# GLA sandwich layer on 8 cores: hidden stores on GpSimd's queue, a 2+2+2 split of the down product, and a second pass of four tiles per step

## What was changed

1. The stores of the first pass (`save_hidden`) are issued on GpSimd's queue, in the order of the steps, and no longer on ScalarE's.
2. The down product takes column blocks 0 and 1 for group 0 alone (32 steps), the same for group 1 alone (32 steps), and blocks 2 and 3 for both (32 steps): 96 steps where there were 112, with the same 2,048 matmuls. 32 tiles of w_down, not 48, are stored and read again, and 12, not 16, are made early. The PSUM banks, semaphore counts, evacuations and statistics follow.
3. Group 1's second pass takes four tiles per step in 16 steps, not two in 32: two ahead of the step's matmuls, two after the second block of tokens; ScalarE copies out the second two at the end of its step. Group 0's stays at two.

```diff
@@ -90,8 +90,8 @@
 STEPS_GU = gate_up_order()
 NGU = len(STEPS_GU)
-DN1, DNJ, LAST = NGU + 48, NGU + 96, NGU + 106
-NSTEP = NGU + 112
+LAST, NSTEP = NGU + 90, NGU + 96
+RATE = [2, 4]
 
 def unit_table():
@@ -143,7 +143,7 @@
     count, last, turn = {"a": 0, "v": 0, "t": 0}, {}, [0]
     sums = iter([(kind, i) for kind in "gud" for i in range(64)])
     sums_left = {"g": 64, "u": 64, "d": 64}
-    JOB, COPY, EARLY = 3.0, 0.76, list(range(8)) + list(range(10, 48, 5))
+    JOB, COPY, EARLY = 3.0, 0.76, list(range(6)) + list(range(8, 32, 4))
     def add_job(what, entry, eng, slots):
         count[eng] += 1
@@ -205,8 +205,8 @@
             else:
                 break
             n += 1
-    for s in range(112):
-        at_step.append(add(("d", s % 48 if s < 96 else s - 48), NGU + s, (0, 1, 2, 7)))
+    for s in range(96):
+        at_step.append(add(("d", s % 32 if s < 64 else s - 32), NGU + s, (0, 1, 2, 7)))
     ns, nl, ne = [0] * RING, [0] * RING, [0] * 8
     for j in jobs:
         if j.early:
@@ -337,9 +337,10 @@
         self.free = [self.spare, self.M] + self.A
         self.b_bc, self.b_q = base
         self.t_load = last + 2
-        self.had = [last + LEAD[n - 2] + q for q in range(2 * nq)]
+        self.rate = RATE[n - 2]
+        self.had = [last + LEAD[n - 2] + q for q in range(4 * nq // self.rate)]
         self.t_abs = [None] * nq
-        self.t_max = [None] + [self.had[2 * j + 1] + 1 for j in range(1, nq)]
+        self.t_max = [None] + [self.had[(4 * j + 3) // self.rate] + 1 for j in range(1, nq)]
         self.t_fold = max(self.t_max[-1], STEP_SUM[2]) + 1
         self.t_col = self.t_fold + (3 if n == 2 else 2)
         self.t_bc = self.t_fold + (5 if n == 2 else 3)
@@ -377,11 +378,24 @@
         for x in XF[2:]:
             if s in x.had:
                 unit["second", x.n - 2, s - x.had[0]] = u
-                u += 2
+                u += x.rate
     return first, saves, unit
 
 FIRST_AT, SAVE_AT, HB = pass_table()
+N_HB = HB["second", 1, 15] + RATE[1]
+
+
+def bank_half(b, g):
+
+    return (0, 0, 1, 0, 1 - g, 1 - g)[b]
+
+
+def done_banks(b):
+
+    return (0, 4, 8, 12, 16, 24)[b]
+
+
 assert XF[0].t_end <= 0 and XF[1].t_end < FIRST_1 and STEP_SUM[1] > XF[1].t_bc + 2
 DOWN_FIRST = STEP_SUM[2] + 4 < XF[2].t_col
 assert DOWN_FIRST or XF[2].t_bc + 2 < STEP_SUM[2] and STEP_SUM[2] + 4 < NGU
@@ -612,7 +626,7 @@
             return s_gu, UNITS[step][-1][0] + 1
         d = step - NGU
         if d % 16 == 15:
-            return s_dnb, (d // 16 + 1) * 4
+            return s_dnb, done_banks(d // 16 + 1)
         assert step < LAST
         return s_dn, d // 16 * 15 + d % 16 + 1
@@ -1019,12 +1033,13 @@
             t.matmul(out=ps[4 + u % 3][:, 0:512], lhsT=hpm_t[:, 0:128], rhs=P2[g][:, oc, :],
                      start=True, stop=True).then_inc(s_hb, 1)
-        def second_pass(g, h):
-            t.wait_ge(s_hld[h // 4], 16 * (g + 1))
-            for i in range(2):
+        def second_pass(g, h, part):
+            rate = XF[2 + g].rate
+            t.wait_ge(s_hld[rate * h // 8], 16 * (g + 1))
+            for i in range(2 * part, 2 * part + 2):
                 u = HB["second", g, h] + i
                 t.wait_ge(s_hbe, u - 2)
-                t.matmul(out=ps[4 + u % 3][:, 0:512], lhsT=hk_t, rhs=P2[g][:, 2 * h + i, :],
+                t.matmul(out=ps[4 + u % 3][:, 0:512], lhsT=hk_t, rhs=P2[g][:, rate * h + i, :],
                          start=True, stop=True).then_inc(s_hb, 1)
         def max_transposes(x):
@@ -1055,7 +1070,7 @@
                 if step in x.had and x.n < 2:
                     hadamard_quad(x, step - x.had[0])
                 elif step in x.had:
-                    second_pass(x.n - 2, step - x.had[0])
+                    second_pass(x.n - 2, step - x.had[0], 0)
                 if step == x.t_col:
                     max_transposes(x)
                 if step == x.t_bc:
@@ -1095,17 +1110,21 @@
         def down(step):
             b, k4 = (step - NGU) // 16, (step - NGU) % 16
             wait_tile(ENT_AT[step])
-            if b in (0, 3):
-                t.wait_ge(s_xq, 8 + 16 * (b // 3) + k4 + 1)
-            for g in range(2) if b == 6 else (b // 3,):
+            if b in (0, 2):
+                t.wait_ge(s_xq, 8 + 16 * (b // 2) + k4 + 1)
+            for g in range(2) if b >= 4 else (b // 2,):
                 for tok in range(CPG):
                     if k4 == 0 and b == 0:
                         t.wait_ge(s_gue, NUNIT - 3 + tok)
-                    elif k4 == 0 and b != 3:
-                        t.wait_ge(s_dev, 4 * (0, 0, 1, 2, 2, 3, 4 + g)[b] + tok + 1)
-                    mm = down_part(step, g, tok, tok + 4 * (b in (3, 5) or g and b == 6))
+                    elif k4 == 0 and b == 2:
+                        t.wait_ge(s_hbe, N_HB)
+                    elif k4 == 0:
+                        t.wait_ge(s_dev, 4 * (0, 0, 0, 1, 2 + g, 4 + g)[b] + tok + 1)
+                    mm = down_part(step, g, tok, tok + 4 * bank_half(b, g))
                     if k4 == 15:
                         mm.then_inc(s_dnb, 1)
+                    if tok == 1 and step in XF[3].had:
+                        second_pass(1, step - XF[3].had[0], 1)
             if k4 < 15:
                 mm.then_inc(s_dn, 1)
@@ -1115,7 +1134,7 @@
                     for step in range(LAST, NSTEP):
                         if g == 0 and tok == 0:
                             wait_tile(ENT_AT[step])
-                        mm = down_part(step, g, tok, 4 * g + tok)
+                        mm = down_part(step, g, tok, tok + 4 * bank_half(5, g))
                     mm.then_inc(s_dnb, 1)
         for step in range(WO0 + 4, 0):
@@ -1474,7 +1493,7 @@
         def magnitude(x, j):
             S, w = SLOTS[x.n], written[x.n]
-            v.wait_ge(s_hbe, HB["second", x.n - 2, 2 * j + 1] + 2)
+            v.wait_ge(s_hbe, HB["second", x.n - 2, (4 * j + 3) // x.rate] + x.rate)
             own.need(w.get(x.M))
             for i in ((0, 1) if j == 1 else (j,)):
                 A = x.A[i % 2]
@@ -1559,7 +1578,7 @@
         def final_stats(g, cb, toks):
             for c in toks:
-                v.wait_ge(s_dev, (24 if cb == 3 else g * 12 + 4 * cb) + (4 * g if cb == 3 else 0) + c + 1)
+                v.wait_ge(s_dev, (8 * g + 4 * cb if cb < 2 else 8 * cb + 4 * g) + c + 1)
                 own(v.bn_stats(out=bsty[g][:, c, 6 * cb:6 * cb + 6],
                                in_=y_t[g][c][:, cb * 512:(cb + 1) * 512]))
                 if cb == 3:
@@ -1675,7 +1694,9 @@
                 continue
             d = step - NGU - 17
             if d >= 0 and d % 16 == 0:
-                final_stats(d // 48, d // 16 % 3, range(CPG))
+                b = d // 16
+                for g in range(2) if b == 4 else (b // 2,):
+                    final_stats(g, 2 if b == 4 else b % 2, range(CPG))
         for g in range(NG):
             for c in range(CPG):
                 final_stats(g, 3, (c,))
@@ -1936,17 +1957,13 @@
             s.activation(out=P2[g][:, oc, :], in_=ps[4 + u % 3][:, 0:512],
                          func=AF.Copy).then_inc(s_hbe, 1)
-        def second_out(g, h):
-            for i in range(2):
+        def second_out(g, h, part):
+            rate = XF[2 + g].rate
+            for i in range(2 * part, 2 * part + 2):
                 u = HB["second", g, h] + i
                 s.wait_ge(s_hb, u + 1)
-                s.activation(out=P2[g][:, 2 * h + i, :], in_=ps[4 + u % 3][:, 0:512],
+                s.activation(out=P2[g][:, rate * h + i, :], in_=ps[4 + u % 3][:, 0:512],
                              func=AF.Copy).then_inc(s_hbe, 1)
-
-        def save_hidden(g, q):
-            s.wait_ge(s_hbe, max(HB["first", g, 4 * q + i] for i in range(4)) + 1)
-            s.dma_start(out=hid_d[g][q * 512:(q + 1) * 512, :].rearrange("(j p) f -> p j f", p=128),
-                        in_=P2[g][:, 4 * q:4 * q + 4, :]).then_inc(s_hst[g], 16)
         def absolute(x, j):
             s.wait_ge(s_fw, x.b_fw + j + 1)
@@ -1972,9 +1989,7 @@
                 if step in x.had and x.n < 2:
                     hadamard_out(x, step - x.had[0])
                 elif step in x.had:
-                    second_out(x.n - 2, step - x.had[0])
-            for g, q in SAVE_AT.get(step, ()):
-                save_hidden(g, q)
+                    second_out(x.n - 2, step - x.had[0], 0)
         def beside_last(step):
             for x in XF:
@@ -2015,11 +2030,14 @@
                         s.activation(out=sig_scr[n_gate % 4][:], in_=P2[g][:, STEPS_GU[step][1], :],
                                      func=AF.Sigmoid).then_inc(s_sig, 1)
                         n_gate += 1
-            elif (step - NGU) % 16 == 15 and step < DNJ:
+            elif (step - NGU) % 16 == 15 and step < LAST:
                 b = (step - NGU) // 16
-                for tok in range(CPG):
-                    s.wait_ge(s_dnb, b * 4 + tok + 1)
-                    evacuate(b // 3, tok, b % 3, tok + 4 * (b in (3, 5)))
```

(19 more changed lines are left out.)

## The program it belongs to

```python
def _L0_ffn_ref(hidden_states, w_gate, w_up, w_down):
    def h_bitlinear(x, w):
        xq = act_quant(fwht(x))      # Walsh-Hadamard along the row, then 8 bits by the row's absmax
        wq = weight_quant(w)         # -1, 0, 1 times mean(|w|) of the whole matrix
        return jnp.einsum('bsh,oh->bso', xq, wq)
    gate = h_bitlinear(hidden_states, w_gate)          # 2048 -> 8192
    up = h_bitlinear(hidden_states, w_up)              # 2048 -> 8192
    return h_bitlinear(jax.nn.silu(gate) * up, w_down) # 8192 -> 2048

x = x + _layernorm(_L0_attn_ref(_layernorm(x), ...))   # gated linear attention, D = 2048
x = x + _layernorm(_L0_ffn_ref(_layernorm(x), w_gate, w_up, w_down))
```

## Baseline

| | |
|---|---|
| time, median of 3 runs | 2247.69 us (2241.21 to 2327.21) |
| profiled execution, its own time | 2252.46 us |
| its span (slowest of 8 cores) | 2250.6 us; the cores 2227.7 to 2250.6 us |
| PE busy | 2114.6 us, 94% |
| ACT busy | 1266.1 us, 56% |
| DVE busy | 1067.2 us, 47% |
| POOL busy | 89.3 us, 4% |
| DMA, mean | 254 GB/s; GpSimd's queue 80.88 MB, ScalarE's 47.20 MB |
| store of four hidden tiles, ScalarE's queue | 32 of 512 KB, 22.3 us to landing (median) |
| gate-and-up matmuls (L1080) | 773.5 to 1774.3 us |
| down matmuls (L1088) | 1774.5 to 2239.8 us |

### Profiler output for the unedited kernel

One profiled execution on the slowest core, in us unless ns is written; L12 is line 12 of the kernel. 1 busy time (PEld: TensorE's weight loads), 2 busy tenths in 40 slices (PEclk: granted clock), 3 DMA queues, 4 the chain that ended last, 5 costly groups with the idle time before them and its releaser, 6 DMA issues.

```text
span 2250.6 us, 30730 instructions; the slowest of 8 cores (2227.7 to 2250.6 us)
## 1 busy us (share of the span) xinstructions
PE 2114.6 (94%) x10392; PEld 987.8 (44%) x10392; DVE 1067.2 (47%) x1581; ACT 1266.1 (56%) x1436; POOL 89.3 (4%) x160
## 2 busy tenths in 40 slices
PE   4899999999889898999999999999798999999998
PEld 2444445555444343444444444444343444444443
DVE  4665143455545958344453443342255764740125
ACT  4633664344436588887776665665465586640231
POOL 1000000000000001000000000000001011100000
PEclk9999999999899999999999999999899999999999
DMA  8679799979865289999999999999878799822346
GB/s 290 218 224 271 197 244 252 223 206 226 204 149 186 75 270 324 325 344 334 339 340 331 327 327 328 322 327 293 262 262 293 271 288 330 306 78 75 119 148 224
DMA packets 112437, 571.26 MB, mean 254 GB/s; under 512 B 11741, under 2 KB 28381, under 8 KB 55966
## 3 DMA queue, kind: packets, MB, share of 16 engines
q1 hardware_dynamic: 62574, 441.23, 59.6%
q0 software_dynamic: 16112, 80.88, 15.2%
q10 hardware_dynamic: 33600, 47.20, 6.6%
HBM read 547.37 MB, written 55.57 MB: 268 GB/s over the span
## 4 chain that ended last, share of the span: by engine, by line
PE 77%; DVE 7%; DMA 7%; issue 4%; ACT 4%; DVEq 0%; ACTq 0%; SPq 0%; POOLq 0%
PE ps L1080 35%; PE ps L1088 17%; PE ps L845 4%; PE ps L866 4%; PE ps L950 2%; PE ps L811 2%; PE ps L736 2%; PE ps L823 2%; PE ps L786 2%; DMA tq<-tern_gu 1%; PE ps L1010 1%; DMA wfb<-wut 1%; PE ps L1019 1%; DMA wq_s<-wq 1%; PE ps L1027 1%
## 5 line engine op out<-in xcount | busy, mean ns | idle before, releaser
L1080 PE MATMUL ps<-xq,tq 128*128 128x512 bf16 x4096 | 914.7, 382 | 19.2 <-DMA tq<-tern_gu 14.4
L1080 PEld LDWEIGHTS ps<-xq,tq 128*128 128x128 fp8e4 x4096 | 402.2, 98 | 511.5 <-issue 39.2
L1088 PE MATMUL ps<-tq,P 128*128 128x512 fp8e4 x2048 | 449.7, 380 | 4.6 <-DVE P L1647 2.3
L1890 ACT ACTIVATE wfb<-wfb,small 128x2048 int8<-128x2048 f32 x192 | 383.0, 1999 | 104.2 <-PE ps L1088 46.3
L1691 ACT ACTIVATE wfb<-wfb 128x2048 f32<-128x2048 f32 x173 | 329.7, 1906 | 120.9 <-DMA wfb<-wut 63.6
L1088 PEld LDWEIGHTS ps<-tq,P 128*128 128x128 bf16 x2048 | 200.3, 98 | 247.9 <-issue 8.9
L1429 DVE TENSOR_SCALAR tq<-wfb 128x2048 fp8e4<-128x2048 int8 x176 | 214.7, 1222 | 180.9 <-ACT wfb L1890 90.4
L1647 DVE SCALAR_TENSOR_TENSOR P<-ps,small,P 128x512 f16<-128x512 f32 x128 | 96.0, 751 | 268.1 <-PE ps L1080 267.9
L1936 ACT ACTIVATE P<-ps 128x512 f16<-128x512 f32 x128 | 71.9, 592 | 130.2 <-PE ps L1019 120.8
L2015 ACT ACTIVATE sig_scr<-P 128x512 f16<-128x512 f16 x128 | 75.8, 619 | 93.6 <-DVE P L1640 89.2
L1624 DVE TENSOR_TENSOR P<-P,sig_scr 128x512 f16<-128x512 f16 x128 | 53.6, 419 | 150.3 <-ACT sig_scr L2015 150.3
(11 more groups left out here) (189 smaller groups left out, 1798.2 us busy)
## 6 DMA issues: line engine op xcount, KB each, us to landing
wfb<-wgt SPq DMA_DIRECT2D x128, 1024.0 KB, 10.1
wfb<-wut SPq DMA_DIRECT2D x128, 1024.0 KB, 12.9
wfb<-wdt SPq DMA_DIRECT2D x128, 1024.0 KB, 10.6
hid<-P ACTq DMA_DIRECT2D x32, 512.0 KB, 22.3
P<-hid POOLq DMA_DIRECT2D x16, 1024.0 KB, 10.6
tq<-tern_d ACTq DMA_DIRECT2D x64, 256.0 KB, 2.8
tern_gu<-tq POOLq DMA_DIRECT2D x52, 256.0 KB, 8.2
tq<-tern_gu ACTq DMA_DIRECT2D x52, 256.0 KB, 6.4
```

The costliest lines, as they stand in the source:

```text
L1080: mm = t.matmul(out=ps[k % 4][:, 0:512], lhsT=tq[e.slot][:, j, :], rhs=xq[g][:, j, :], start=(j == 0), stop=(j == 15))
L1088: mm = t.matmul(out=ps[bank][:, 0:512], lhsT=XQ_DST[2 + g][k4][:, kk * 512 + tok * 128: kk * 512 + tok * 128 + 128], rhs=w[:, kk * 512:(kk ...
L1890: s.activation(out=w.bitcast(I8T)[:, 0:D], in_=w, func=AF.Copy, scale=is_col[:, m:m + 1]).then_inc(s_wsc, 1)
```

## Forecast, written ahead of the run

The prediction took TensorE to bound the kernel where the change acts. It summed -9 us (stores' queue), -1 us (bank exchange) and +3 us (new waits) to -7 us: 2240 us, between 2224 and 2257 us.

## On the chip

New time over old: 1.0048, so close to no change.

The changed kernel is slower: 2255.86 us (median) against 2247.06 us for the kernel before, a ratio of 1.0048 with an interval of 1.0033 to 1.0063, so 10.8 us by the ratio. The medians also count some executions in which the cores of one die ran at a lower clock; the ratio leaves them out.

What follows compares the result with a forecast made beforehand.

Steps and rivals of the forecast that it cites:

- The gain from the stores' queue: Gate-and-up ternary copies behind first-pass stores on ScalarE's queue: moving the stores to GpSimd's saves 5 to 14 us.
- The loss in the first 24 steps: Start of the down product: about 25 MB in 16 steps takes 75 us against TensorE's 69; 3 us lost, up to 6.
- ScalarE's sum of 4.16 us a step: Down steps with four second-pass matmuls and a new tile: ScalarE's 2.00 + 2 x 1.08 us stays just under TensorE's 4.31.
- The gain from the new split: Down product: one exchange of PSUM banks less gives 1 us.
- The strongest way to the other side: GpSimd's queue delivers hidden tiles or frees load buffers late, stretching steps 8 to 24 by 1 us or more: about 2262 us.

## Afterwards

### Why the prediction was wrong

I forecast 2240 us, 7 us faster; the kernel became 10.8 us slower by the ratio. The main cause: the change doubled the rate of group 1's second pass and kept the rule by which its reads are issued, so that a read of 1 MB was asked for two steps ahead of its use and not six. Such a read takes about 12 us to land, and TensorE wanted it after 8. TensorE waited 6.6 to 10.7 us for these reads on the eight cores and ran at half its clock for some microseconds behind the longest waits. With the reads issued six steps ahead and all else as changed, the down stage went from 476.1 to 467.7 us and the kernel to 1.0008 (0.9994 to 1.0022) of the time before. With the reads two steps ahead and all else as before, the kernel took 1.0166 (1.0140 to 1.0193) of it.

**The gain from the stores' queue (minus 5 to 14 us, taken as 9) does not exist.** I saw that TensorE waited for ternary copies issued on ScalarE's queue, saw three stores just ahead of one of them on the same queue, and took the order on the queue for the cause. With the stores alone moved to GpSimd's queue the kernel took 1.0001 (0.9985 to 1.0017) of the time before, and the waits stayed at 2.7 to 6.7 us. The DMA engines were full there, whoever issued (core 6): in the kernel before their share was 1.00 from 1560 to 1576 us and 0.98 in the 14 us of the wait itself, in the changed kernel 1.00 from 1560 to 1600 us. That full DMA engines are what these waits of 3 to 8 us come from is argued from this and not tested; that the queue isn't their cause is shown. I had judged the cause by who stands ahead in one queue, with one wait of 14.4 us on one core as its size, though another core showed 5.1 us. The Trainium skill, DMA: Bandwidth & Descriptors, in "Issuing engines are not separate DMA queues", says that DMAs started by different engines end up on the same 16 DMA engines and interleave; the runs agree (1.0001, and 1.0056 against 1.0048 with the stores moved back in the changed kernel). Whether the single 14.4 us wait had to do with the stores stays open: a wait of 14 us was seen on one core in each of two traces with the stores on ScalarE's queue, and in none of the three with them on GpSimd's, but also in none of three others with them on ScalarE's.

**The loss in the first 24 steps (3 us, 6 at most) had the right place and the wrong mechanism.** I reckoned with bytes: 25 MB in 16 steps, 75 us at 337 GB/s against 69 us of matmuls. In the changed kernel that bound was not what TensorE waited for. In its two bad stretches the DMA engines moved 288 and 247 GB/s; with the reads issued earlier they reached 344 to 347 GB/s at a share of 1.00, and the waits for hidden tiles were gone on five of eight cores in the changed kernel (2.0 us at most on the others) and on all eight in the kernel before with four tiles per step and early reads. Only with the earlier reads did something like it appear: on five cores ScalarE stood still for 1.3 to 5.0 us until a stored ternary tile had landed, and their down stage was up to 6 us longer than that of the other three; whether the full DMA engines caused that is not shown. A transfer has a time from issue to landing beside its share of the bandwidth, and I never set the one beside the other, though both were at hand: 2 steps x 4.31 us = 8.6 us, against 10.6 us from issue to landing for a read in the profile of the kernel before (11.8 us in the changed one).

**ScalarE's sum of 4.16 us a step, "just under" TensorE's 4.31, left a job out.** In the first steps of the faster second pass ScalarE still widens group 0's quantised hidden tiles for the down product, 1.9 to 2.0 us each, and from 1800 to 1820 us it is busy for 20.00 of 20 us. TensorE waits for its copies in many of these steps, by about half a microsecond, and once for 2.0 us while the sums of four blocks of tokens are copied out ahead of the second half of the step. With four tiles per step, early reads and nothing else changed the stage took 471.9 us, 6.1 more than before, with 5.7 to 5.9 us of such waits (1.0 to 2.5 before), and steps with widening took 5.63 us each, not 4.31: ScalarE bounds them. These two lines of the changed kernel show the 2.0 us:

```profile
1839.24 2.42 ACT L1922 ACTIVATE xq<-ps,deq 128x512 f16<-128x512 f32 x4
...
1842.29 0.38 PE L1042 MATMUL ps<-P,hi_t 128*128 128x512 f16 x1 [2.00 <-ACT P L1965]
```

**The gain from the new split (1 us) was too small.** Two waits of the kernel before are gone in the changed one: 2.7 us at exchanges of banks, and 2.3 us in the first down step for the last product of the gate-and-up stage (what in the split ends the second is not shown). With early reads in both, the new split (and the stores' queue, which moved nothing) takes the stage from 471.9 to 467.7 us, 4.2 us. With late reads it takes it from 484.4 to 475.4 us, 9.0 us; why it is worth more there is not shown.

**The strongest way to the other side** was named as GpSimd's queue delivering hidden tiles late, at 2262 us. Hidden tiles were late, but not by the stores on that queue: with the stores back on ScalarE's the down stage took 475.4 us, the same. GpSimd's own order has a part in it, since a read stands behind the store of a ternary tile, and with late reads alone (two tiles per step) one was wanted 5.8 us after its issue where two steps are 7.8 us.

So the sum, as the runs have it for the down stage: late reads +8.4 us (with the clock behind them), four tiles per step +6.1 us, the new split -4.2 us, the stores' queue 0; together +10.3 us, from 465.8 to 476.1 us. The shares depend on the order in which the parts are added: with the old split late reads cost 12.5 us and not 8.4, and with late reads the new split gives 9.0 us and not 4.2.

### What to carry to other kernels

When a loop is made to consume faster, work out again in microseconds how far ahead each load is issued: a rule written in steps or tiles shrinks with the rate, and the time from issue to landing doesn't (here it was 11.8 us, and 16.7 us where the DMA engines were full). Free bandwidth in the stretch is no answer to that question; here DMA engines at 0.64 to 0.79 beside a wait for a DMA were the sign of a late issue. And before the order on one queue is blamed for a wait, look at the DMA engines' share in that stretch: here it was 0.98 to 1.00, and another queue changed nothing.

### What was not expected of the hardware

A short wait of TensorE costs more than itself. Behind a wait of 4.0 us the next eight matmuls came 0.43 us apart and not 0.22, which is 1.2 GHz against 2.4 GHz, and the granted clock of that 20 us stretch was 0.83. With late reads as the only change, at two tiles per step, core 0's five waits added up to 32.8 us, and the 16 matmuls behind the one of 6.36 us took 5.85 us in place of 3.62. The Trainium skill, TensorE: Matmul & The Clock Gate, in "What's actually happening", has 1.2 GHz for an idle array and 2.4 GHz for a busy one; the spacings here agree.

A store of 512 KB in pieces of 1 KB landed after 11.2 us (median) on GpSimd's queue and after 22.3 us on ScalarE's in the kernel before (14.1 to 15.2 us on ScalarE's in the pages of the four other runs that had it there), and the time of the kernel did not move with it.
